# Softmax bytes transposed in pairs and widened on GpSimd, with the router for four tiles at once

## The diff under test

ScalarE writes the exponentials as packed bytes, 2048 a row. The transfer takes them as 1024 words of 16 bits, so each transposed word holds the bytes of two neighbouring keys. GpSimd copies each unit's 2048 transposed bytes a row to bfloat16 in the same order, one instruction a unit, into one of three buffers. The value matmuls read their weights from it with a step of two, and the setup transposes the values in the same key order. The constant high byte, the sums of the values and the eight subtracting matmuls are gone. The router runs for groups of four tiles (the last groups have three and one), with operations of up to 128 elements a row. The layernorm's reciprocal root moves from GpSimd to VectorE.

```diff
@@ setup: no sums of values (v_corr), values transposed in the order of key pairs
                     for m in range(4):
+                        first_key = (2 * g + m // 2) * 2 * P + m % 2
                         for c in range(C):
                             ins = tensor.transpose(tb[:, (2 * m + c) * P:(2 * m + c + 1) * P],
-                                                   vTi[:, c, (4 * g + m) * P:(4 * g + m + 1) * P], ident_b[:])
+                                                   vTi[:, c, first_key:first_key + 2 * P - 1:2], ident_b[:])
...
-                        ins = tensor.matmul(bank(k)[0:2, (m // 2) * D:(m // 2 + 1) * D], ones_b[:],
-                                            v_int[:, 4 * g + m, :], start=(m % 2 == 0), stop=(m % 2 == 1))
-                    ins.then_inc(sum_mm, 1)
...
-                    dve.then(vector.tensor_copy(vs_hi, sums))
-                    vector.tensor_tensor(vs_lo, sums, vs_hi, ALU.subtract).then_inc(sum_s, 1)
-                    vector.wait_ge(sum_s, g + 1)
-                    dve.then(vector.tensor_scalar(vs_lo, vs_lo, ident[0:2, 1:2], None, ALU.mult))
-                    dve.then(vector.scalar_tensor_tensor(
-                        out=v_corr[0:2, 2 * g:2 * g + 2, :].rearrange("p n d -> p (n d)"), in0=vs_hi,
-                        scalar=ident[0:2, 0:1], in1=vs_lo, op0=ALU.mult, op1=ALU.add))
@@ buffers
-        NB, NW, MR = 4, 3, 8
-        words = sb("words", [P, NW, T], U16)
-        pT = sb("pT", [P, NB, NT, P], F16)
+        NW, NP, NB, MR = 3, 4, 3, 8
+        room = sb("room", [P, (NW + NP) * T // 4 + NB * T // 2])
+        words = room[:, 0:NW * T // 4].bitcast(U8).rearrange("p (b t) -> p b t", b=NW)
+        word_pairs = room[:, 0:NW * T // 4].bitcast(U16).rearrange("p (b t) -> p b t", b=NW)
+        pairs_T = room[:, NW * T // 4:(NW + NP) * T // 4].bitcast(U16).rearrange("p (b c q) -> p b c q", b=NP, q=P)
+        bytes_T = room[:, NW * T // 4:(NW + NP) * T // 4].bitcast(U8).rearrange("p (b c q s) -> p b c q s", b=NP, q=P, s=2)
+        pT = room[:, (NW + NP) * T // 4:].bitcast(BF16).rearrange("p (b c q s) -> p b c q s", b=NB, s=2, q=P)
-        LAG_X, LAG_V = 3, 6
+        LAG_X, LAG_C, LAG_V = 3, 6, 7
@@ TensorE, value matmuls
-                        if half == 0:
-                            tensor.wait_ge(*turned(v))
-                            if h == 0 and t > 0:
-                                tensor.wait_ge(n_out, t)
+                        tensor.wait_ge(s_wide, v + 1)
+                        if half == 0 and h == 0 and t > 0:
+                            tensor.wait_ge(n_out, t)
                         for kt in range(half * NT // 2, (half + 1) * NT // 2):
-                            ins = tensor.matmul(bank(7)[:, cols], pT[:, v % NB, kt, :], v_int[:, kt, cols],
+                            ins = tensor.matmul(bank(7)[:, cols], pT[:, v % NB, kt // 2, :, kt % 2], v_int[:, kt, cols],
                                                 start=(kt == 0), stop=(kt == NT - 1))
-                            if kt % 2 == 0:
-                                tensor.matmul(bank(7)[:, cols], minus_offset[:], v_corr[:, kt // 2, cols],
-                                              start=False, stop=False)
@@ ScalarE
-            scalar.wait_ge(filled, 1)
...
-                            bytes_of[:, a % NW, half * (T // 2):(half + 1) * (T // 2), 0:1],
-                            banks[:, b0:b0 + 2, :].rearrange("p m (n o) -> p (m n) o", o=1), ACT.Exp,
+                            words[:, a % NW, half * (T // 2):(half + 1) * (T // 2)],
+                            banks[:, b0:b0 + 2, :].rearrange("p m n -> p (m n)"), ACT.Exp,
@@ GpSimd
+        def pool_widen(u):
+            gpsimd.wait_ge(*turned(u))
+            if u >= NB:
+                gpsimd.wait_ge(s_pv, u - NB + 1)
+            gpsimd.tensor_copy(pT[:, u % NB], bytes_T[:, u % NP]).then_inc(s_wide, 1)
...
-            gpsimd.memset(words[:], 0x6400).then_inc(filled, 1)
...
                 pool_post(4 * i)
+                if 0 <= i - LAG_C < U:
+                    pool_widen(i - LAG_C)
@@ the transfer
                     sync.wait_ge(s_exp, 2 * a + 2)
-                    if a >= NB:
-                        sync.wait_ge(s_pv, a - NB + 1)
-                    sync.dma_start_transpose(pT[:, a % NB, :, :], word_f16[:, a % NW, :]).then_inc(s_turn[a % NB], 16)
+                    if a >= NP:
+                        sync.wait_ge(s_wide, a - NP + 1)
+                    sync.dma_start_transpose(pairs_T[:, a % NP], word_pairs[:, a % NW]).then_inc(s_turn[a % NP], 16)
@@ router: groups of tiles; the operations then run over n tiles of 32 elements
+        CLOSE = 34
+        GROUPS = [(t0, min(G, NT - 1 - t0)) for t0 in range(0, NT - 1, G)] + [(NT - 1, 1)]
+        GAPS = [8] * (len(GROUPS) - 2) + [4, 2]
...
+        def routes(slot):
+            for g, (t0, n) in enumerate(GROUPS):
+                o = slot - first_slot(t0 + n - 1) - CLOSE
+                if 0 <= o < 44 + GAPS[g] * K * n:
+                    yield g, t0, n, o
...
-                then(alu.tensor_tensor(w3[:], w3[:], w2[:], ALU.mult))
-                then(alu.tensor_tensor(w4[:], w3[:], w3[:], ALU.mult))
+                then(alu.tensor_tensor(a3, a3, a2, ALU.mult))
+                then(alu.tensor_tensor(a4, a3, a3, ALU.mult))
@@ VectorE: the layernorm's reciprocal root
+                elif s == 12:
+                    vector.wait_ge(mv_s, t + 1)
+                    dve.then(vector.tensor_scalar(v, mean_var[:, 1:2], 1e-5, None, ALU.add))
                 elif s == 14:
-                    vector.wait_ge(v_eps, t + 1)
-                    vector.tensor_scalar(r.bitcast(I32), v.bitcast(I32), 1, None, ALU.arith_shift_right).then_inc(seed1, 1)
+                    dve.then(vector.tensor_scalar(r.bitcast(I32), v.bitcast(I32), 1, None, ALU.arith_shift_right))
+                elif 15 <= s <= 21:
+                    newton(dve.then, vector, s - 15, r, v, small[:, 2:3], rstd_s)
```

More of the change, by code:

```diff
@@ L144, in build @@
         got_w, got_l = 4 * 16, 3 * 16
-        consts, zeroed, zero_corr = sem("consts"), sem("zeroed"), sem("zero_corr")
+        consts, zeroed = sem("consts"), sem("zeroed")
         slots_clear = sem("slots_clear")
@@ L316, in act_turn_item @@
                 if n == KEYS and m == 0:
-                    scalar.wait_ge(zeroed, 1)
+                    scalar.wait_ge(slots_clear, 16)
                     scalar.wait_ge(v_gone, 1)
@@ L449, in dve_turn_item @@
             if n == KEYS:
+                vector.wait_ge(slots_clear, 16)
                 vector.wait_ge(v_gone, 1)
@@ L472, in build @@
         small = sb("small", [P, 8])
[L473 to L480, removed]
+        G = 4
+        logit = sb("logit", [P, G, E])
+        relu = sb("relu", [P, G, E])
+        w1, w2, w3, w4 = (sb(f"w{n}", [P, G, E]) for n in range(1, 5))
+        choose = sb("choose", [P, G, E + 8])
+        chosen = sb("chosen", [P, G, E + 8])
+        top = sb("top", [P, G, 8])
+        top4 = sb("top4", [P, G, 8])
+        mask_b = sb("mask_b", [P, G, E], BF16)
         heads_out = xn
         U = NT * H
-        LAG_X, LAG_V = 3, 6
-        bytes_of = words[:].bitcast(U8).rearrange("p b (t two) -> p b t two", two=2)
-        word_f16 = words[:].bitcast(F16)
+        LAG_X, LAG_C, LAG_V = 3, 6, 7
         half_a, half_b = bank(2)[:, 0:D], bank(2)[:, D:2 * D]
-        filled, fillers = sem("filled"), sem("fillers")
+        fillers = sem("fillers")
         s_mm, s_max, s_two, s_neg, s_bias, s_sc, s_exp, s_pv = (
             sem(n) for n in ("s_mm", "s_max", "s_two", "s_neg", "s_bias", "s_sc", "s_exp", "s_pv"))
-        s_turn = ring("s_turn", NB)
+        s_turn = ring("s_turn", NP)
+        s_wide = sem("s_wide")
         n_sum, n_rec, n_max, n_out = (sem(n) for n in ("n_sum", "n_rec", "n_max", "n_out"))
-        heads_mm, heads_s, out_mm, x2_s, mv_s, v_eps, seed1, rstd_s, xn_s = (
-            sem(n) for n in ("heads_mm", "heads_s", "out_mm", "x2_s", "mv_s", "v_eps", "seed1", "rstd_s", "xn_s"))
+        heads_mm, heads_s, out_mm, x2_s, mv_s, rstd_s, xn_s = (
+            sem(n) for n in ("heads_mm", "heads_s", "out_mm", "x2_s", "mv_s", "rstd_s", "xn_s"))
         x2T_mm, x2T_s, logit_mm, logit_s = (sem(n) for n in ("x2T_mm", "x2T_s", "logit_mm", "logit_s"))
@@ L546, in pe_post @@
                     ins.then_inc(logit_mm, 1)
[L547 to L555, removed]
+            for g, t0, n, o in routes(slot):
+                if o == 38:
+                    tensor.wait_ge(mask_s, g + 1)
+                    if g > 0:
+                        tensor.wait_ge(load_s, t0)
+                        tensor.wait_ge(key_s, g)
+                    if t0 + n == NT:
+                        tensor.wait_ge(logit_s, NT)
+                    ranks = half_b[:, 0:n * E].rearrange("p (n e) -> p n e", n=n)
+                    tensor.matmul(ranks, before[:], mask_b[:, 0:n], start=True, stop=False)
+                    for m in range(n - 1):
```

(154 more changed lines are left out.)

49 lines of the change are left out of this document (7 added, 42 removed).

## What the kernel has to compute

```python
q, k, v = ...                       # q scaled by 1/4; heads of width 16
q = _fq_sym(q, axis=-1)             # integers -127..127 times a scale
k = _fq_sym(k, axis=-1)
v = _fq_sym(v, axis=2)
attn = softmax(q @ k.T)             # 16 heads, 2048 x 2048
attn = _fq_unsigned(attn, axis=-1)  # round(attn / (max/255)): bytes 0..255 times a scale
x = x + tanh(g_xattn) * ((attn @ v) @ Wp + bp)
hidden = layernorm(x)
scores = sqrt(softplus(hidden @ router_w.T))
idx = top_k(scores + expert_bias, 4)
# each token goes to its 4 experts, and all go to a shared one
x = x + tanh(g_ffn) * (sum over experts of share * (silu(g) * u) @ wd.T)
```

## The kernel as it stood

| what | value |
|---|---|
| median of 3 runs (lowest to highest) | 1303.0 us (1300.68 to 1304.94) |
| profiled execution: its time, its span | 1300.56 us, 1299.3 us |
| mean granted clock of TensorE | 0.915 |
| 160 to 400 us: busy VectorE, ScalarE, GpSimd; DMA share | 209.98, 199.29, 74.77 us; 1.06 |
| 400 to 700 us: the same | 253.67, 235.78, 121.53 us; 1.07 |
| 700 to 960 us: the same | 213.46, 199.49, 102.60 us; 1.04 |
| transposing transfers, all bytes moved | 256 issues; 192.19 MB |
| 1060 to 1300 us (experts): DMA share | 0.49 |

### One profiled run, no edit

How to read it: one execution, slowest core, us unless ns; L and a number is a source line. 1 busy time by engine, 2 the same in 40 slices (tenths; PEclk the granted TensorE clock), 3 DMA queues, 4 the chain that set the end, 5 groups by cost and what they waited for, 6 DMA issues and landing times.

```text
span 1299.3 us, 28123 instructions
## 1 busy us (share of the span) xinstructions
PE 1028.4 (79%) x9983; PEld 614.9 (47%) x9983; DVE 998.6 (77%) x2226; ACT 804.8 (62%) x1455; POOL 555.1 (43%) x1387
## 2 busy tenths in 40 slices
PE   4978688989889888888788798877886389999700
PEld 2555344544445444444444454444444267888500
DVE  5679798989889787888788887877773677666743
ACT  0455598978778787788688787866773034555200
POOL 9163301434443353344334433434334265554476
PEclk9989699989899899999999998989896689999955
DMA  4000099999999999999999999999999035555344
GB/s 163 9 1 1 1 179 174 205 165 180 185 182 182 160 166 188 178 174 199 154 189 182 171 172 170 180 155 164 166 168 250 7 110 147 163 163 154 103 130 125
DMA packets 569085, 192.19 MB, mean 148 GB/s; under 512 B 540163, under 2 KB 558979, under 8 KB 568692
## 3 DMA queue, kind: packets, MB, share of 16 engines
q1 hardware_dynamic: 558418, 167.05, 72.2%
q0 software_dynamic: 9712, 20.95, 6.3%
q10 hardware_dynamic: 818, 2.39, 0.5%
HBM read 39.16 MB, written 16.96 MB: 43 GB/s over the span
## 4 chain that ended last, share of the span: by engine, by line
PE 32%; DMA 30%; DVE 18%; ACT 9%; POOL 6%; issue 5%; DVEq 0%; ACTq 0%; POOLq 0%
DMA pT<-words 26%; PE banks L559 11%; DVE hmax L825 8%; ACT words L635 7%; PE banks L988 7%; PE banks L1002 3%; DMA pT<-y_rows,y_i 3%; PE banks L597 2%; POOL pT L1226 2%; PE banks L968 2%; PE banks L534 1%; DMA x_sb<-in_x 1%; PE banks L274 1%; PE banks L600 1%; DVE root_t L376 1%
## 5 line engine op out<-in xcount | busy, mean ns | idle before, releaser
L825 DVE TENSOR_REDUCE hmax<-banks 128x1 f32<-128x512 f32 x1024 | 652.8, 682 | 97.7 <-PE banks L559 94.1
L635 ACT ACTIVATE words<-banks,nbias,sq 128x1024 uint8<-128x1024 f32 x512 | 615.2, 1205 | 173.0 <-DMA pT<-words 95.2
L559 PE MATMUL banks<-arena 128*128 128x512 bf16 x2048 | 566.6, 395 | 33.2 <-DVE hmax L825 25.0
L597 PE MATMUL banks<-arena,pT 128*128 128x16 bf16 x4096 | 231.3, 170 | 90.4 <-DMA pT<-words 89.7
L559 PEld LDWEIGHTS banks<-arena 128*128 128x128 bf16 x2048 | 166.4, 100 | 258.4 <-DVE hmax L825 167.4
L597 PEld LDWEIGHTS banks<-arena,pT 128*128 128x128 f16 x4096 | 211.0, 97 | 139.7 <-DMA pT<-words 118.6
L600 PE MATMUL banks<-v_corr,minus_offset 128*128 128x16 f16 x2048 | 202.4, 169 | 0.0
L600 PEld LDWEIGHTS banks<-v_corr,minus_offset 128*128 128x128 f16 x2048 | 167.6, 97 | 51.0 <-issue 4.7
L762 POOL TENSOR_TENSOR nb_t<-umax,neg_sq 128x2 f32<-128x2 f32 x128 | 25.1, 196 | 324.8 <-DVE umax L856 211.9
L1202 POOL DMA_INDIRECT pT<-x_norm,v_corr x95 | 93.9, 988 | 69.5 <-PE banks L968 61.7
L1043 ACT ACTIVATE words<-words 128x128 f32<-128x128 f32 x111 | 34.4, 309 | 128.9 <-DVE words L1070 128.9
(11 more groups left out here) (258 smaller groups left out, 1148.1 us busy)
## 6 DMA issues: line engine op xcount, KB each, us to landing
arena<-in_experts SPq DMA_DIRECT2D x33, 384.0 KB, 6.2
y_rows<-words SPq DMA_DIRECT2D x95, 128.0 KB
pT<-words SPq DMA_TRANSPOSE x256, 5.0
x2T<-in_ctxT ACTq DMA_DIRECT2D x1, 2048.0 KB, 9.8
x_sb<-in_x SPq DMA_DIRECT2D x1, 2048.0 KB, 14.6
x_norm<-xn SPq DMA_DIRECT2D x16, 128.0 KB, 2.5
out_y<-x_sb SPq DMA_DIRECT2D x16, 128.0 KB, 2.5
pT<-x_norm,v_corr POOLq DMA_INDIRECT x95, 3.1
```

What stands on the lines that cost most here:

```text
L559: return tensor.matmul(out, qT[:, t, h, :], kT[:, h // 2, k0:k0 + 512], start=True, stop=True)
L597: ins = tensor.matmul(bank(7)[:, cols], pT[:, v % NB, kt, :], v_int[:, kt, cols], start=(kt == 0), stop=(kt == NT - 1))
L635: scalar.activation(bytes_of[:, a % NW, half * (T // 2):(half + 1) * (T // 2), 0:1], banks[:, b0:b0 + 2, :].rearrange("p m (n o) -> p (m n ...
L825: vector.tensor_reduce(hmax[:, u % MR, m:m + 1], bank(j % 2), AX.X, ALU.max).then_inc(s_max, 1)
```

## Expected

Transfers were taken to set attention's pace, with VectorE the next limit (busy 677 of 800 us) and GpSimd the risk. 1303 - 45 (attention) - 10 (setup) = about 1247 us, 8 in 10 between 1208 and 1300; slower 0.15.

## Timing with the edit

New time over old: 1.089, so slower.

The changed kernel took 1420.7 us (median of 4 runs, 1418.98 to 1424.32) against 1304.0 us before (4 runs): a ratio of 1.089, 95% interval 1.084 to 1.094, so 8.9% slower. The forecast was 1247 us.

The account below looks back on a forecast made before the run.

Parts of the forecast that it names:

- The transfers set the pace: In attention, the transfer of 512 KB a head sets the pace; halving its bytes brings it under 2 us a head.
- the 55 us of the forecast: Saving in the 800 us of attention, which become about 745; 45 us of it were kept in the sum.
- The copy takes 1.8 to 2.4 us: GpSimd's widening of 2048 elements; with 0.2 us for the bias pair and about 0.5 for router and stores, 2.5 to 3.1.
- the 3.0 us a unit that VectorE allows: In attention, the time a head within which GpSimd's 2.5 to 3.1 us should fit; GpSimd was named the risk.
- three buffers absorb short bursts: Between GpSimd's copy and the value matmuls: three widened buffers absorb only short bursts.
- The sum's 45 us of gain: Attention's term in the sum: 55 us saved, 45 kept, since some of GpSimd's work will come bunched.
- VectorE takes over small operations for 20 to 25 us: Reciprocal root moved to VectorE: about 14 small operations a tile, some 20 to 25 us in all.
- The row maxima were put at 2.73 us of a head: VectorE's row maxima in attention: 4 x 682 ns = 2.73 us of a 3.21 us head.
- 1303 - 45 - 10: The whole kernel's sum: 1303 us before, less 45 in attention and 10 in the setup, about 1247 us.
- The strongest way to the other side: GpSimd's copy takes 2.9 us, from wider conversion or VectorE contention; GpSimd needs 3.6 us a head, kernel near 1390 us.
- The setup gives 10 us: Setup without the sums of the values: four groups at 3.9 instead of 6.5 us give 10 us; a 5.2 us fill goes, mostly hidden.
- the groups of four tiles as a small help: Grouping the router gives back a few of the 20 to 25 us that VectorE takes over.

## Review

### Why the prediction was wrong

**The main cause.** The widening is one GpSimd copy of 1893 ns a unit, 256 times, in the one queue through which GpSimd also hands small results to VectorE. It is the length of this copy that makes the kernel slower. With only half of the bytes copied (1040 ns a copy), the other half of the weights left out and all other instructions kept, the kernel took 1316.4 instead of 1420.7 us. With an eighth of them (402 ns a copy) it took 1281.4 us, which is 24 us below the kernel before. So the full copy costs 139 us more than a short one. Without most of this cost a part of the 56 us that were hoped for is there, 24 us, but not all of it.

**The copy reaches the others in three ways.**
1. It holds VectorE. In attention 24 of VectorE's 135 products of one element a row, which read two tensors of SBUF for the layernorm's root, began while a copy ran. They took 1.53 to 3.20 us instead of 0.15 to 0.16, and each ended within 0.03 us of a copy's end. Together this is 42 us more than their usual length. With the same products in the form with a scalar operand none of 66 that began beside a copy was held (203 to 216 ns), and the kernel took 1385.9 us, 35 us less. The Trainium skill, "SBUF — State Buffer", section "Who interferes with whom", has a VectorE instruction with two SBUF inputs contend with a GpSimd instruction that reads SBUF. By this rule the one-element products are held and the row maxima, which read PSUM, are not, and the trace agrees (all 24 held; the 453 maxima that began beside a copy took 685 ns on average, the others 683 ns). The Trainium skill, "SBUF — State Buffer", section "Summary: rules for kernel authors", has the one of the two that issues second block until the first finishes. Here 18 of the 24 were let go at the end of the copy beside which they had begun, and six were held on through a second one (2.80 to 3.20 us).
2. It delays small results in GpSimd's in-order queue. VectorE waited 47.7 us at 15 tile ends for a 0.2 us addition of the normalization that stood behind a copy, and at some tile ends behind the router's operations too, up to 7.3 us at a time. Before the change this wait was 18.2 us. With the addition ahead of them the kernel took 1398.0 us, 23 us less. Both edits together gave 1356.4 us, 64 us less.
3. What remains, 51 us above the kernel before, goes for the larger part with the copy's backlog while a group's router runs. With both edits TensorE still waited 73.1 us for widened bytes, and the three tiles with a group's router took 67 to 68 us each, where they took 57 us on average with an eighth of the copy. About 17 us of the rest lie after the last exponential. This third share was not isolated by a run of its own: it is what two edits left and shorter copies mostly removed.

**Point by point.**
- The transfers set the pace, and halving the bytes ends that wait: right. The DMA share fell from 1.06 to 0.50 and below, and the time from issue to landing from 5.0 to 3.0 us. Tile 1 (the first 16 heads), which has no other work beside it, went from 43.6 to 40.1 us, and from 165 to 198 us in it VectorE was busy 32.4 of 33 us, so VectorE is the next limit, as forecast. Taken 16 times this is 56 us, the 55 us of the forecast. But even with an eighth of the copy attention as a whole gained 28 us (795.4 instead of 823.0), so half of it did not come even with a short copy.
- The copy takes 1.8 to 2.4 us, and GpSimd needs 2.5 to 3.1 us a unit (one head of one tile): right, 1.893 us and 634.8 / 256 = 2.48 us a unit. **The step that failed is the next one:** that GpSimd with this load fits into the 3.0 us a unit that VectorE allows, since three buffers absorb short bursts, and that the bunching of its work costs only 10 of the 55 us saved. An average budget says nothing of the order within a queue, nor of VectorE's instructions being held. At the end of a tile VectorE waits for GpSimd in the middle of its own queue, and nothing buffers that. In the three tiles with a group's router GpSimd has up to eight router operations of 0.30 to 0.55 us between two copies, and these tiles took 72 us instead of 53 to 56 before. The sum's 45 us of gain was a loss of 105 us in attention (928.2 against 823.0 us). No run changed the number of buffers.
- VectorE takes over small operations for 20 to 25 us: too little, and this left out what GpSimd does at the same time. The 14 operations of a tile have a usual length of 0.14 to 0.16 us each, 2.1 us a tile and 34 us in all, and the 24 that were held took 42 us more.
- The row maxima were put at 2.73 us of a head, 4 times 682 ns. These instructions overlap: 995 of them kept VectorE busy for 634.0 us, which is 2.55 us a head. The sum did not use this figure. Its terms, 1303 - 45 - 10, give 1248 us and not 1247.
- The strongest way to the other side is a copy of 2.9 us, and then 1390 us: the side was named and the way was another. The copy was never stretched, it stretched VectorE's operations. The chance of 0.15 for a slower kernel was too low for an engine that goes from 307 to 635 us busy in attention and stands in the other engines' way.
- The setup gives 10 us: it gave about 2, since the first exponential starts 158.9 instead of 161.3 us after the first instruction. That is no more than kernels with this same setup differ by: in six variants of the changed kernel it started at 158.8 to 163.3 us. The steps with the sums were in the chain of before, but the time that they took went to other waits. Without the sums VectorE waits 10.3 us for GpSimd's operations there (three times).
- The part after the last exponential was taken as unchanged and grew from 315.0 to 330.6 us. The router's last store starts 57 us after the last exponential instead of 41, and the first gather for the experts starts after 68 us instead of 52.
- The forecast took the groups of four tiles as a small help. They are more: with the router for each tile by itself the changed kernel took 1488.4 us, 68 us more, as VectorE waited for GpSimd's router in 15 places instead of three.

The weights read with a step of two are not a cause: a weight load took 100 ns against 96, and the kernels with shorter copies, one of them faster than the kernel before, kept them.

TensorE's granted clock was 0.88 from 400 to 700 us instead of 0.97. In stretches after TensorE had waited for VectorE, a score matmul ran at the lower of the two levels (1.2 GHz), 0.57 to 0.63 us instead of 0.38: 318 of 2048 did, and 113 before. With half of the copy the clock was 0.92 and 168 did. The clock went with the idle time. VectorE waited 68.4 us in attention for score matmuls, less than the 91.1 us before, so the slow matmuls alone do not explain the loss; how much the clock adds by itself was not tested.

### What to carry to other kernels

When work moves to a lightly loaded engine, look at who waits for this engine in the middle of its queue, and put those small results ahead of the long instruction, since an average load below the pace is no proof that it fits. Look also at the forms of the instructions on VectorE beside a long GpSimd copy: here all 24 products of two SBUF tensors that began beside a copy were held until a copy ended, and none of 66 one-element products with a scalar operand was. Removing a limit that is near the next one is worth little: here the transfers were full, and removing that was worth 3.5 us of 43.6 in the tile with no other work.

### What was not expected of the hardware

- A VectorE product of one element a row with two SBUF tensors took up to 3.2 us, longer than one GpSimd copy of 1.89 us. Six were held through two copies in a row, and nine were let go at the end of the first of two.
- The layernorm's subtraction with one tensor input of 256 float32 elements a row was held as well (1209 and 1013 ns on average in two kernels, 409 ns before). The one-element products with a scalar operand never were (135 times 203 to 216 ns, 66 of them beside a copy).
- A VectorE product of 256 elements a row with one input in PSUM and one in SBUF was not held: 12 that began beside a copy took 0.41 us, as they did before the change.
- GpSimd's copy was not lengthened by any of this: 1879 to 1910 ns from bytes to bfloat16 (1893 on average), 1040 ns for half and 402 ns for an eighth. That is about 0.83 ns an element and 0.19 us beside it.
